# Row maxima turned by VectorE and ordered through DRAM, in a ternary-weight gated linear unit

**Profile.** How to read it: one execution, slowest core, us unless ns; L and a number is a source line. 1 busy time by engine, 2 the same in 40 slices (tenths; PEclk the granted TensorE clock), 3 DMA queues, 4 the chain that set the end, 5 groups by cost and what they waited for, 6 DMA issues and landing times.

```text
span 1528.9 us, 30630 instructions
## 1 busy us (share of the span) xinstructions
PE 1463.4 (96%) x12164; PEld 1204.6 (79%) x12164; DVE 996.9 (65%) x1352; ACT 707.7 (46%) x1149; POOL 325.7 (21%) x386
## 2 busy tenths in 40 slices
PE   5887798999999999999999999999999999999998
PEld 3876685887878788787878888787888878787883
DVE  5766476675667666675766666576676657576565
ACT  5766454453535345353435534343553535354342
POOL 3564012111222212112121201212120121222000
PEclk8999898999999999999999999999999999999999
DMA  5347976757556565666656475665647666555623
GB/s 172 129 161 225 282 220 139 218 181 203 183 155 181 172 202 177 193 185 184 175 161 216 148 198 181 186 175 165 209 149 210 192 177 187 156 192 158 198 104 83
DMA packets 175972, 274.57 MB, mean 180 GB/s; under 512 B 125296, under 2 KB 125872, under 8 KB 158448
## 3 DMA queue, kind: packets, MB, share of 16 engines
q1 hardware_dynamic: 175856, 272.83, 59.6%
HBM read 215.78 MB, written 27.39 MB: 159 GB/s over the span
## 4 chain that ended last, share of the span: by engine, by line
issue 59%; PE 23%; POOL 11%; DVE 3%; DMA 2%; ACT 2%; SPq 0%; POOLq 0%; DVEq 0%; ACTq 0%
PE banks L1121 17%; PE banks L1238 4%; POOL xs L524 3%; POOL ssum L516 1%; POOL ssum L518 1%; DMA hT<-xs 1%; POOL ssum L508 1%; POOL rstd L475 1%; POOL xs L514 1%; PE banks L1095 1%; ACT tern L601 1%; POOL ssum L509 1%; DMA wwin<-ws_scratch 1%; PE banks L1297 0%; DVE wwin L802 0%
## 5 line engine op out<-in xcount | busy, mean ns | idle before, releaser
L1121 PE MATMUL banks<-hT,wwin 128*128 128x256 f16 x7680 | 871.9, 274 | 32.4 <-ACT ta L616 19.0
L1121 PEld LDWEIGHTS banks<-hT,wwin 128*128 128x128 f16 x7680 | 753.0, 98 | 127.5 <-issue 22.1
L1121 PE MATMUL banks<-hT,wres 128*128 128x256 f16 x3072 | 362.4, 275 | 3.1 <-DMA hT<-xs 3.1
L1121 PEld LDWEIGHTS banks<-hT,wres 128*128 128x128 f16 x3072 | 302.9, 99 | 43.0 <-issue 3.3
L823 DVE TENSOR_TENSOR tcd<-banks,tcd 128x512 f32<-128x512 f32 x128 | 88.4, 691 | 216.6 <-PE banks L1121 216.6
L1238 PE MATMUL banks<-tern,q 128*128 128x512 bf16 x960 | 214.5, 379 | 0.0
L853 DVE TENSOR_TENSOR runmax<-tcd,runmax 128x1024 f32<-128x1024 f32 x112 | 139.6, 1246 | 106.1 <-ACT tcd L642 106.1
L1238 PEld LDWEIGHTS banks<-tern,q 128*128 128x128 bf16 x960 | 94.0, 98 | 103.3
L616 ACT COPY ta<-banks 128x512 f32<-128x512 f32 x128 | 75.0, 586 | 216.8 <-PE banks L1121 216.8
L651 ACT ACTIVATE tcd<-tcd,unscale 128x512 f32<-128x512 f32 x128 | 92.4, 722 | 140.3 <-DVE tcd L823 138.8
L862 DVE TENSOR_TENSOR h<-h,banks 128x1024 f32<-128x1024 f32 x128 | 154.8, 1211 | 0.0
(11 more groups left out here) (108 smaller groups left out, 846.9 us busy)
## 6 DMA issues: line engine op xcount, KB each, us to landing
wwin<-ws_scratch SPq DMA_DIRECT2D x120, 1280.0 KB, 5.7
xres<-in_x_dram SPq DMA_DIRECT2D x68, 256.0 KB, 7.1
out_dram<-xres SPq DMA_DIRECT2D x128, 128.0 KB, 2.4
xin<-in_x_dram SPq DMA_DIRECT2D x60, 256.0 KB, 4.0
ws_scratch<-wwin SPq DMA_DIRECT2D x8, 1280.0 KB, 7.7
stage<-in_L_cond_up_w_dram SPq DMA_DIRECT2D x16, 512.0 KB, 4.5
sc<-scale_scratch SPq DMA_DIRECT2D x60, 128.0 KB, 3.8
q<-in_L_cond_down_w_dram SPq DMA_DIRECT2D x4, 1024.0 KB, 7.4
```

What stands on the lines that cost most here:

```text
L1121: last = pe.matmul(ps[:, jj * TH:(jj + 1) * TH], wtile(u, w, w_part, jj, k), hT[:, par, a, a_part, k, :], start=fresh and first, stop=jj = ...
```

**Old kernel.**

| | before |
|---|---|
| median of three runs (lowest to highest) | 1533.14 us (1532.29 to 1535.07) |
| the profiled execution | 1530.69 us |
| its span in the profile | 1528.9 us |
| TensorE matmul busy | 1463.4 us (96%) |
| VectorE busy | 996.9 us (65%) |
| ScalarE busy | 707.7 us (46%) |
| GpSimd busy | 325.7 us (21%) |

**Task.**

```python
scale = cond @ norm_w.T + 1.0
ms = jnp.mean(x * x, axis=-1, keepdims=True)
h = x * (scale[:, None, :] * jax.lax.rsqrt(ms + EPS))
u = h @ up_w.T
val, gate = jnp.split(u, 2, axis=-1)
h = val * jax.nn.gelu(gate, approximate=False)
# act_quant: s = 127 / clip(max(abs(h), axis=-1), 1e-5); clip(round(h * s), -128, 127) / s
hq = act_quant(h)
wq = weight_quant(down_w)      # -1, 0 or 1, times one mean
y = hq @ wq.T + x
```

**Change tried.** The folded maxima are turned by VectorE in 32x32 blocks and reduced within each block, which gives, for each quarter of the partitions, the maxima of all tokens. Four stores put these into a DRAM scratch in token order, and one load brings back four partial maxima for each token. The scales are found in the first unit of the next group, where TensorE spreads them and VectorE scales and rounds the first unit's values. The last group keeps the transposes of TensorE. The core of the diff:

```diff
+    max_dram = nc.dram_tensor("max_scratch", [4, 4, 32, TG], F32).ap()
...
+        mpart = sb("mpart", [P, 4, TG], F32)
+        mquad = sb("mquad", [P, 4, TG], F32)
...
+            def store_max(g):
+
+                sp.wait_ge(mpart_ready, 2 * g + 2)
+                for c in range(4):
+                    sp.dma_start(max_dram[c].rearrange("b t i -> t b i"),
+                                 mpart[c * 32:(c + 1) * 32, :, :]).then_inc(mpart_stored, 16)
+
+            def load_max(g):
+                sp.wait_ge(mpart_stored, 64 * (g + 1))
+                sp.dma_start(mquad[:, :, :], max_dram.rearrange("c b t i -> (b t) c i")).then_inc(mquad_loaded, 16)
...
+            store_max(1)
             turn_sums(2, 1, 0)
+            load_max(1)
...
             for g in range(2, G - 2):
                 units(g, (g + 1) % 2, True)
+                store_max(g)
                 turn_sums(g + 1, 1, (g + 1) % 2)
+                load_max(g)
                 load_x(g + 2, 0)
                 store_group(g - 1)
             units(G - 2, 1, True)
+            store_max(G - 2)
             turn_sums(G - 1, 1, 1)
+            load_max(G - 2)
             store_group(G - 3)
...
                 if u == 0:
                     if not isinstance(g, int) or g > 0:
-                        act.wait_ge(maxT_ready, g)
+                        act.wait_ge(mpart_ready, 2 * g)
                     act.activation(runmax2[:, :, :, :], src, ACT.Abs).then_inc(abs_ready, 1)
...
+            def turn_blocks(g):
+
+                for s in range(2):
+                    dve.wait_ge(max_ready, g + 1)
+                    dve.transpose(runmax2[:, s, 1, :], runmax2[:, s, 0, :]).then_inc(blocks_turned, 1)
+                dve.wait_ge(blocks_turned, 2 * g + 2)
+                for s in range(2):
+                    dve.tensor_reduce(mpart[:, :, 2 * s:2 * s + 2].rearrange("p b i -> p i b"),
+                                      runmax2[:, s, 1, :].rearrange("p (i b n) -> p i b n", i=2, b=4), AX_X,
+                                      ALU.max).then_inc(mpart_ready, 1)
...
-            def token_scales(g):
-                dve.wait_ge(maxT_ready, g + 1)
-                dve.tensor_reduce(mtok[:, :], stat_ps.rearrange("p (i f) -> p i f", i=TG), AX_X,
-                                  ALU.max).then_inc(mraw_ready, 1)
+            def token_scales(g, last=False):
+                if last:
+                    dve.wait_ge(maxT_ready, 1)
+                    dve.tensor_reduce(mtok[:, :], stat_ps.rearrange("p (i f) -> p i f", i=TG), AX_X,
+                                      ALU.max).then_inc(mraw_ready, 1)
+                else:
+                    dve.wait_ge(mquad_loaded, 16 * g + 16)
+                    dve.tensor_reduce(mtok[:, :], mquad[:, :, :].rearrange("p c i -> p i c"), AX_X,
+                                      ALU.max).then_inc(mraw_ready, 1)
                 dve.wait_ge(mraw_ready, g + 1)
...
-            def between(g, more=True):
+            def between(g):
                 add_residual(g - 1, 0, down_ps[0])
                 add_residual(g - 1, 1, down_ps[1])
-                token_scales(g)
+                add_residual(g - 1, 2, down_ps[0])
+                add_residual(g - 1, 3, down_ps[1])
+
+            def between_last(g):
+                add_residual(g - 1, 0, down_ps[0])
+                add_residual(g - 1, 1, down_ps[1])
+                token_scales(g, True)
                 add_residual(g - 1, 2, down_ps[0])
                 quant_scale(g, 0)
-                if not more:
-                    quant_round(g, 0, q_last)
-                    quant_scale(g, 1)
+                quant_round(g, 0, q_last)
+                quant_scale(g, 1)
                 add_residual(g - 1, 3, down_ps[1])
                 output_scales(g)
 
-            def group(g, more):
+            def group(g, more, turned=True):
 
                 for u in range(NU):
                     n = g * NU + u
                     if u > 0:
                         glu1(n - 1, u - 1)
-                    quant_round(g - 1, u, q)
-                    if u > 0:
+                        quant_round(g - 1, u, q)
                         max_step(g, u - 1)
+                    else:
+                        token_scales(g - 1)
                     value1(n, u)
+                    if u == 0:
+                        output_scales(g - 1)
                     if more:
                         tile_of_unit(g, u)
                     gate2(n, u)
+                    if u == 0:
+                        quant_scale(g - 1, 0)
+                        quant_round(g - 1, 0, q)
                     if u < NU - 1:
                         quant_scale(g - 1, u + 1)
                     value2(n, u)
@@ -1071,6 +1126,8 @@
                 glu1(g * NU + NU - 1, NU - 1)
                 max_step(g, NU - 1)
                 fold_max(g)
+                if turned:
+                    turn_blocks(g)
 
...
-            group(G - 1, False)
-            between(G - 1, False)
+            group(G - 1, False, False)
+            between_last(G - 1)
...
-                if special and u == 0:
-                    turn_max(0)
...
-                if special and u == 0:
-                    spread_scales(0)
+                if g > 0 and u == 0:
+                    spread_scales(g - 1)
...
-            def turn_max(g):
-                pe.wait_ge(max_ready, g + 1)
+            def turn_max():
+                pe.wait_ge(max_ready, G)
...
-                    if i == 1:
-                        turn_max(g + 1)
-                    if i == 2:
-                        spread_scales(g + 1)
+                    if g == G - 2 and i == 1:
+                        turn_max()
+                    if g == G - 2 and i == 2:
+                        spread_scales(G - 1)
```

More of the change, by code:

```diff
@@ L232, in bass_bitlinear_glu_kernel @@
         maxT_ready = sem("maxT_ready")
+        blocks_turned = sem("blocks_turned")
+        mpart_ready = sem("mpart_ready")
+        mpart_stored = sem("mpart_stored")
+        mquad_loaded = sem("mquad_loaded")
         mraw_ready = sem("mraw_ready")
@@ L396, in _ @@
             turn_sums(1, 1, 1)
+            store_max(0)
+            load_max(0)
             load_x(2, 0)
@@ L1005, in _ @@
             fold_max(0)
+            turn_blocks(0)
             dve.wait_ge(asum_ready, KD)
@@ L1039, in _ @@
             fold_max(1)
+            turn_blocks(1)
             output_scales(0)
-            def between(g, more=True):
+            def between(g):
                 add_residual(g - 1, 0, down_ps[0])
                 add_residual(g - 1, 1, down_ps[1])
-                token_scales(g)
+                add_residual(g - 1, 2, down_ps[0])
[4 more added lines that the diff above has]
+                token_scales(g, True)
                 add_residual(g - 1, 2, down_ps[0])
                 quant_scale(g, 0)
-                if not more:
-                    quant_round(g, 0, q_last)
-                    quant_scale(g, 1)
+                quant_round(g, 0, q_last)
+                quant_scale(g, 1)
                 add_residual(g - 1, 3, down_ps[1])
                 output_scales(g)
-            def group(g, more):
+            def group(g, more, turned=True):
                 for u in range(NU):
```

**After the run.** New time over old: 1.0119, so slower.

The kernel after takes 1552.86 us, the median of four runs (1551.13 to 1556.1), beside 1532.8 us for the kernel before: 1.19% slower, a ratio of 1.0119 with a 95% interval of 1.0096 to 1.0141. The time lies above the range of the prediction. The profiled execution has a span of 1549.9 us, 21.0 us more than before.

The account below looks back on a forecast made before the run. The prediction took TensorE, busy 96% of the span, as the bound. The 6.6 us of removed transposes were eaten; about 3 us for the third down block and 3 us for the weight load gave 1539 us, between 1530 and 1550 us.

Parts of the forecast that it names:

- forecast loss of 6 us: Whole kernel: about 3 us from the later third down block plus 3 us from the late weight load, giving 1539 us.
- The scales, found in the first unit, hide under products: Next group's first unit: finding the scales there hides under TensorE's products; no loss was put on it.
- Block turns and reductions take 1.55 us, and the third down block starts 0.2 us later: VectorE, ahead of the first residual add: delay eats the 0.44 us saved and loses 0.2 us more, about 3 us over 14 groups.
- The queue pushes the first weight load to the edge, 0.2 us per group: DMA queue: added stores, load and wait push the group's first weight load some 3 us later; 0.2 us per group, 3 us.

**Why the prediction was wrong.**

The direction was right and the size was not: 1539 us forecast, between 1530 and 1550 us, and 1552.86 us measured against 1532.8 us. The forecast loss of 6 us was made of 3 us for a later third block of the down projection and 3 us for a later weight load. The main cause of the loss is one that the prediction called hidden and put at nothing: scaling the first unit's values in the first unit delays the second unit by 0.79 us in each of 13 groups, 10.3 of the 21.0 us between the two profiles.

**"The scales, found in the first unit, hide under products" is the step that failed.** The first unit now has one scaling of 1.21 us and one rounding of 0.69 us more between the gate sum and the second value sum. The value sum, both gated products, then ScalarE's magnitudes, squares and its copy of tb (a sum taken out of TensorE's bank) all follow in order, and the second unit's fifth product needs the bank that this copy frees. The prediction looked at whether the scales are found in time, which they are, and not at what stands behind the scaling. In the trace of the kernel after the order on both engines is:

```profile
1088.73 1.21 DVE L899 TENSOR_TENSOR h<-h,banks 128x1024 f32<-128x1024 f32 x1
...
1090.04 0.69 DVE L906 TENSOR_SCALAR q<-h 128x1024 bf16<-128x1024 f32 x1
1090.65 1.21 DVE L899 TENSOR_TENSOR h<-h,banks 128x1024 f32<-128x1024 f32 x1
...
1091.78 0.69 DVE L854 TENSOR_TENSOR tb<-banks,tb 128x512 f32<-128x512 f32 x1
...
1096.38 0.57 ACT L648 COPY tb<-banks 128x512 f32<-128x512 f32 x1
...
1097.00 4.10 PE L1178 MATMUL banks<-hT,wwin 128*128 128x256 f16 x36 [0.63 <-ACT tb L648]
```

The second unit takes 9.96 us instead of 9.17 us, 0.79 us more, in 13 groups 10.3 us. With this order alone put into the kernel before it took 1539.67 instead of 1532.99 us, a ratio of 1.0046 (1.0028 to 1.0064), and a group that waits for no weights (an undisturbed group) 88.8 instead of 88.04 us. With the second unit's scaling alone moved out of the chain the kernel after fell from 1552.86 to 1546.71 us. The warning stood in the trace of the kernel before, whose first full group already had this order of work, and with it this wait:

```profile
183.10 4.10 PE L1121 MATMUL banks<-hT,wwin 128*128 128x256 f16 x36 [0.61 <-ACT tb L622]
```

**"Block turns and reductions take 1.55 us, and the third down block starts 0.2 us later" was right.** In the kernel after the first residual add stands behind them:

```profile
1071.46 0.69 DVE L883 TENSOR_TENSOR runmax<-runmax 128x512 f32<-128x512 f32 x1
...
1072.18 0.77 DVE L890 STREAM_TRANSPOSE runmax<-runmax 128x256 f32<-128x256 f32 x2
1072.99 0.75 DVE L893 TENSOR_REDUCE mpart<-runmax 128x8 f32<-128x256 f32 x2
1073.65 1.40 DVE L937 SCALAR_TENSOR_TENSOR xres<-banks,ctok,xres 128x512 f32<-128x512 f32 x2
```

The add starts 2.19 us after the fold does, 1.58 us more than the 0.61 us of before; one block transpose takes 0.42 us and one reduction 0.42 us in the mean. The wait for the add takes 0.66 us of TensorE's time and the four transposes had taken 0.44 us, so the group loses 0.22 us (forecast 0.24 us), about 3 us in all. With the turns moved behind that add the kernel after took 1545.54 us, and its shortest group 88.40 instead of 89.05 us.

The Trainium skill, page "VectorE: DVE Perf Modes", section "The three transpose paths", says that VectorE turns independent 32x32 blocks only. The profile agrees as far as it goes: two block transposes of 128x256 stood for the turn, and the maxima of the four quarters still had to be brought together through DRAM. No run here tries a turn across blocks.

**"The queue pushes the first weight load to the edge, 0.2 us per group" was right in mechanism, but in the kernel after little of it shows.** The prediction had the issue some 3 us later; in the kernel after it is 4.5 to 7.5 us behind the start of a group's first product, against 2.8 to 4.3 us before (medians 5.5 and 2.8 us). In this group it is 4.96 us (1086.33 less 1081.37 us in the timeline of the kernel after), behind stores of the maxima that wait for the block turns:

```profile
1073.77 1.75 SPq L367 DMA_DIRECT2D max_scratch<-mpart  x4
...
1081.21 5.08 SPq L379 DMA_DIRECT2D out_dram<-xres  x8
...
1081.37 2.78 PE L1178 MATMUL banks<-hT,wres 128*128 128x256 f16 x24
...
1086.33 5.16 SPq L357 DMA_DIRECT2D wwin<-ws_scratch  x2
```

Five of the 13 second units wait for these weights, 3.7 us. But the second units that wait for tb alone take 9.97 us, and these five take 9.98, 9.98, 10.32, 10.66 and 10.04 us, so the weights add only 1.1 us there, where the forecast had 3 us. The rest was hidden behind the longer chain: with both VectorE moves made, nine waited, 9.4 us, and the kernel took 1541.84 us. The stores and the load alone, added to the kernel before, changed nothing that can be measured (1533.09 against 1534.12 us, ratio 0.9992, 0.9972 to 1.0012). There the stores went out 9.4 us ahead of a group's first product, and the load 3.5 to 4.9 us behind it; in the kernel after the stores wait for the block turns and go out 7.6 us ahead. The five groups with waits are also the five in which the four stores took 3.0 to 3.3 us to issue instead of 1.75 us; why is open. With both moves made and the load put ahead of the stores, these waits are gone and the kernel took 1528.94 us.

**Left out of the sum: the time ahead of group 2,** 6.2 us in the profiles. Of these, 3.0 us are there before the first block turn (168.55 us) runs: group 1 starts at 160.77 instead of 157.76 us. In all eight profiles it starts between 157.76 and 161.87 us, in kernels without block turns as late as 160.16 us, so this part can be scatter. The block turns of group 0 also stand ahead of the sum that the ternary weights need, 1.6 us, and two units of group 1 wait for weights, 3.2 us, of which a part comes back in shorter waits later in that group. In the three profiles without block turns group 2 starts at 270.1 to 270.5 us, in the five with them at 272.9 to 278.1 us.

The pieces close in the profiles. Of the 21.0 us, 10.3 us are the second units, 2.9 us the third down blocks (0.22 us in 13 groups), 1.2 us weight waits beyond those of the kernel before, 6.2 us the time ahead of group 2 and 0.5 us the end. With the scaling of the second unit later, the turns behind the add and the load ahead of the stores, an undisturbed group takes 87.61 instead of 89.05 us, 1.44 us less, which is 0.79 and 0.65 us; in 13 groups that is 18.7 us. Another 2.3 us come off ahead of group 2, and the span falls by 20.8 us (the median by 23.9 us, from 1552.86 to 1528.94 us). What is left is the idea of the change by itself: an undisturbed group of 87.61 instead of 88.04 us, which is the 0.44 us of four transposes, and a ratio of 0.9953 (0.9935 to 0.997) to the kernel before. The gain was real and smaller than the waits that its placement made.

**What to carry to other kernels.**

When work moves on an engine with slack, follow what stands behind it on that engine and on the next one, in program order, up to the bottleneck engine; whether its own result comes in time answers only half of the question. A gap that closes shows the next one: here two waits removed brought up a third, a transfer issued late, and only the three together gave the gain. Where a queue issues in program order, put the transfer with the least slack ahead of the waits for new data.

**What the runs showed of the hardware.**

Five small DMAs per group on the same queue, 2 KB and 8 KB each and in 16-byte pieces, cost no measurable time in the kernel before (ratio 0.9992, 0.9972 to 1.0012). In the kernel after four stores took 1.75 us to issue in nine of 15 groups and 3.0 to 3.6 us in six; a store landed 1.9 us after its issue and the load 2.7 us after (medians).

In the kernel after, VectorE stood idle for 3.5 to 4.1 us ahead of the first reduction of a first unit five times, 18.9 us together, with nothing in the profile that it waited for; the load that the reduction reads had landed at 455.04 us in the group shown:

```profile
459.77 0.18 DVE L916 TENSOR_REDUCE mtok<-mquad 128x4 f32<-128x16 f32 x1 [4.14 <-issue]
...
460.41 0.17 DVE L923 TENSOR_SCALAR stok<-minv 128x4 f32<-128x4 f32 x1
...
461.23 0.60 PE L1152 MATMUL banks<-ident,stok 128*128 128x128 f32 x4
```

The five groups are 4, 6, 8, 10 and 12, where VectorE starts a new pass of its loop over two groups. In the kernel before the idle time at this place is 0.36 to 0.41 us; all five kernels with the block turns have 3.4 to 4.2 us there, and 46 packets on the profile's second instruction queue instead of 20. Whether instructions had to be loaded again was not tested.

The scales were ready only 0.65 us before TensorE spread them, so it cost nothing here, but the slack was nearly used up. In that group the four stores took 3.32 us to issue, and the first weight load came 6.96 us behind the group's first product. Why issue slows in some groups was not tried and stays open.
